# Layer 0 attention: six products of score parts instead of nine, two heads at once in two row tiles

## The chip, the cores and the metric

The kernel runs on one core of a Trainium2 chip. The core has five engines that run side by side and meet through semaphores: TensorE (PE in the rows; its weight loads are PEld), VectorE (DVE), ScalarE (ACT), GpSimd (POOL) and SyncE (SP), whose DMA queue moves most of the data. The metric is the device time of one execution in microseconds (us). The kernel before took 819.64 us, the median of three runs (818.99 to 821.37).

## The reference

Two transformer layers over 16 sequences of 256 tokens, 128 features, all in fp32:

```
xn = layernorm(x)
# layer 0: causal attention, 16 heads of 8, and two of 8 gated experts a token
scores  = einsum('bshi,bthi->bsth', q, k)        # q, v, k = xn @ Wqvk
weights = softmax((scores + causal mask) / sqrt(128), over t)
x = x + einsum('bsth,bthi->bshi', weights, v) @ Wo + top2_experts(xn)
xn = layernorm(x)
# layer 1: retention of 8 heads of 16, and top-p experts
x = x + retention(xn) + top_p_experts(xn)
```

The change lies in the scores of layer 0 and in what makes their operands ready.

## The kernel before

**Precision by parts.** TensorE multiplies bf16 numbers at full rate. A fp32 q or k is therefore split into three bf16 parts, high, middle and low, whose sum is the number. A score of one head is a sum over 8 features; over pairs of parts it becomes a sum over 9 x 8 = 72 rows (`R0`). For it the operands lie as stacks in SBUF: `k_st` holds the three parts of k three times one under the other, `q_st` each part of q three times. Row 73 holds ones in `k_st` and the negated row maxima in `q_st`, so that a product with 73 rows gives the score minus its maximum.

**The preparation** goes through the 16 sequences in a software pipeline: layernorm, transposes, the product with the weights of q and k (`w_q`, `w_k`, in PSUM 128 x 512: 256 columns of q, 256 of k), and the split. ScalarE writes the high parts (`parts0`), VectorE subtracts them from PSUM (`rest0`, line 1042: `qk_rest`), GpSimd first finishes the low parts of the sequence before (`low0`, line 585, a subtraction) and then rounds the middle parts (`middle_parts`, line 591, a cast). SyncE stores the six parts to DRAM (`keep_parts`), and `load_pair` brings them back, half a sequence (8 heads) at a time, as stacks: one transfer for k, whose three parts are read three times, and three for q.

**The slots.** The attention then runs as 64 slots of 4 heads of one sequence (`GPB0` = 4 slots a sequence). The order on each engine is written by hand in its function `slot(g)`; later engines are ahead or behind by whole slots. For slot g:

- TensorE computes the scores twice. Queries on partitions, for the row maxima: for the first 128 queries (`scores_early(g + 3)`, lines 1519 and 1523) and for the last 128, which see twice the keys (`scores_late(g + 3)`, lines 1532 and 1536); lines 1519 and 1532 first put the causal mask into PSUM by a product of a mask with an identity.
- VectorE takes the maxima (`row_max_first`, line 1188; `row_max_second`, line 1193), TensorE turns them (`turn_max`, line 1550), ScalarE negates them, and a small DMA writes them into `q_st` (`move_max`).
- TensorE computes the scores with keys on partitions and the maxima row in (`scores_t(g)`, lines 1568 and 1571), ScalarE takes exponentials of the 128 x 1536 block in one instruction (line 850) into one of two `probs` buffers.
- GpSimd sets what lies beyond the diagonal to zero (`cut_off`, line 667). In slots for which `by_table` holds (24 to 39) TensorE puts a third mask into PSUM instead, and GpSimd does other work.
- TensorE weighs the values one slot later (`weigh(g - 1)`, lines 1588 and 1594; a column of ones gives the denominator), ScalarE evacuates, TensorE transposes back (`turn_out(g - 2)`, line 1689), VectorE divides (lines 1273 and 1275).
- Once a sequence TensorE turns all heads (`turn_heads`) and multiplies by the output weights (`attention_out`, line 1703), and VectorE adds that to x.

Slots 0 to 21 also carry the routing of the experts (VectorE above all: `mark_best`, `take_counts`, the marking of rows and tiles at line 1137; on TensorE `count` and `find_slots`, the lookup products of slot `FIND` = 20). Between slots 31 and 32 stands the whole stage of layer 0's experts (`middle`). After the last slot follow four tail slots (`TAIL0`), in which the transposes for layer 1 begin, and then layer 1, which the change leaves alone.

## Time and profile before

| | before |
|---|---|
| device time, three runs | 818.99, 819.64, 821.37 us |
| the profiled execution: its own time, and its span | 820.98 us, 819.2 us |
| TensorE busy | 740.7 us (90%) |
| TensorE weight loads, beside it | 580.2 us (71%) |
| VectorE busy | 550.8 us (67%) |
| ScalarE busy | 420.4 us (51%) |
| GpSimd busy | 319.6 us (39%) |
| chain of waits that ended last | TensorE 77%, VectorE 7%, issue 4%, DMA 4%, ScalarE 3% |

The span is the time from the first to the last instruction that the profiler recorded; the execution's own time has a little around it. A busy share is a mean over stages with different limits: the preparation (about 0 to 60 us), the slots with routing (about 60 to 157), the other slots up to the experts, the experts of layer 0, the slots after them (to about 325), and layer 1, more than half of the span. In the rows, times are counted from the span's start. A row in time order gives start, duration, engine, line, operation, out<-in, shapes and how many instructions are grouped; brackets at its end give the engine's idle time ahead of it and what released it.

### The profile page before, as it was taken

The page shows a single profiled execution, that of the slowest core. Times are in us where ns is not written, and L with a number is a line of the kernel's source. Part 1 is how long each engine was busy: PE and PEld are TensorE (multiplying, and loading weights), DVE is VectorE, ACT ScalarE, POOL GpSimd, SP SyncE. Part 2 cuts the span into 40 slices and gives each one's busy share as a digit, 9 for nine tenths or more (in the row PEclk, how much of TensorE's full clock was granted, in tenths as well). Part 3 has the DMA queues.
Part 4 walks back from the last instruction along what each step waited for, and adds up shares of the span by engine and source line. Part 5 has one row for each costly group of instructions (what it writes and reads, how often), then busy time and mean ns, then how long its engine had stood idle before and what let it go on. Part 6 is the DMA issues. An engine that isn't in the chain of part 4 may idle for free.

```text
span 819.2 us, 17712 instructions
## 1 busy us (share of the span) xinstructions
PE 740.7 (90%) x6148; PEld 580.2 (71%) x6148; DVE 550.8 (67%) x1059; ACT 420.4 (51%) x788; POOL 319.6 (39%) x408
## 2 busy tenths in 40 slices
PE   3767898998999998788988799999999999999997
PEld 3644556776777666675666588888888888888885
DVE  4955789764567776676987566666666666666565
ACT  4733545555556667866766344444444444444442
POOL 1762547462064866012877364121211121212111
PEclk9986979999999999997999699999999999999999
DMA  5672546332034552001111361212111121212100
GB/s 183 206 227 98 178 155 221 101 120 80 7 109 151 177 160 62 2 2 40 54 54 53 93 146 52 61 44 64 51 41 62 51 63 39 64 49 61 44 14 14
DMA packets 58131, 70.72 MB, mean 86 GB/s; under 512 B 6608, under 2 KB 37840, under 8 KB 58064
## 3 DMA queue, kind: packets, MB, share of 16 engines
q1 hardware_dynamic: 56320, 67.46, 26.9%
q0 software_dynamic: 1024, 2.10, 0.9%
q8 instruction: 42, 0.69, 0.3%
q10 hardware_dynamic: 720, 0.27, 0.1%
q14 instruction: 25, 0.20, 0.1%
HBM read 53.80 MB, written 15.86 MB: 85 GB/s over the span
## 4 chain that ended last, share of the span: by engine, by line
PE 77%; DVE 7%; issue 4%; DMA 4%; ACT 3%; POOL 2%; SPq 1%; ACTq 0%; DVEq 0%
PE ps L1660 23%; PE ps L1881 21%; PE ps L1588 4%; PE ps L1769 3%; PE ps L1571 3%; PE ps L1536 3%; PE ps L1519 2%; PE ps L1568 2%; PE ps L1724 2%; PE ps L1689 1%; PE ps L1594 1%; PE ps L1523 1%; DMA q_st<-m_neg 1%; PE ps L1532 1%; PE ps L1790 1%
## 5 line engine op out<-in xcount | busy, mean ns | idle before, releaser
L934 ACT ACTIVATE f_h<-ps 128x512 fp32r<-128x512 f32 x256 | 152.9, 598 | 197.6 <-PE ps L1660 197.6
L1407 DVE SCALAR_TENSOR_TENSOR f_l<-ps,f_h 128x512 fp32r<-128x512 f32 x256 | 176.1, 691 | 114.6 <-ACT f_h L934 113.5
L1660 PE MATMUL ps<-x_hl,w_h 128*128 (+1 forms) x512 | 201.4, 393 | 0.0
L766 POOL TENSOR_TENSOR acc<-acc,yt 128x512 f32<-128x512 f32 x55 | 70.9, 1289 | 249.9 <-DVE yt L1445 249.9
L850 ACT ACTIVATE probs<-ps 128x1536 f32<-128x1536 f32 x64 | 92.8, 1450 | 69.3 <-PE ps L1571 69.3
L1660 PEld LDWEIGHTS ps<-x_hl,w_h 128*128 128x128 f32 x512 | 96.9, 189 | 19.7
L1881 PE MATMUL ps<-f_l,w_h 128*128 128x512 f32 x256 | 100.0, 391 | 0.3 <-DVE f_l L1407 0.3
L1660 PE MATMUL ps<-x_hl,w_l 128*128 (+1 forms) x256 | 100.1, 391 | 0.0
L1881 PE MATMUL ps<-f_h,w_h 128*128 128x512 f32 x256 | 100.0, 391 | 0.0
L1881 PE MATMUL ps<-f_h,w_l 128*128 128x512 f32 x256 | 99.8, 390 | 0.0
L667 POOL TENSOR_SCALAR_AFFINE_SELECT probs<-probs 128x512 f32<-128x512 f32 x96 | 64.9, 700 | 78.2 <-ACT probs L850 78.0
L1193 DVE TENSOR_REDUCE m<-ps 128x4 f32<-128x1024 f32 x64 | 77.7, 1213 | 5.3 <-PE ps L1536 5.3
L1881 PEld LDWEIGHTS ps<-f_l,w_h 128*128 128x128 f32 x256 | 48.2, 188 | 10.9 <-DVE f_l L1407 1.0
L1881 PEld LDWEIGHTS ps<-f_h,w_h 128*128 128x128 f32 x256 | 48.2, 188 | 10.0
L1881 PEld LDWEIGHTS ps<-f_h,w_l 128*128 128x128 f32 x256 | 48.2, 188 | 10.0
L1660 PEld LDWEIGHTS ps<-x_hl,w_l 128*128 128x128 f32 x256 | 48.4, 189 | 9.6
L1273 DVE RECIPROCAL rden<-ps 128x8 f32<-128x8 f32 x64 | 13.2, 206 | 52.7 <-PE ps L1689 52.4
L1188 DVE TENSOR_REDUCE m<-ps 128x4 f32<-128x512 f32 x64 | 43.6, 681 | 6.1 <-PE ps L1523 6.1
L1588 PE MATMUL ps<-probs,v_ring 128*16 128x256 f32 x512 | 41.3, 395 | 2.2 <-DVE wv_tok L1275 2.2
L1356 DVE TENSOR_TENSOR sc<-ps,upto 128x1024 f32<-128x1024 f32 x32 | 37.7, 1216 | 8.1 <-PE ps L1769 7.9
L1445 DVE SCALAR_TENSOR_TENSOR yt<-ps,b,gate_b 128x512 f32<-128x512 f32 x56 | 41.6, 742 | 1.4 <-PE ps L1881 1.4
L1536 PE MATMUL ps<-k_st,q_st 72*128 72x256 bf16 x256 | 41.3, 286 | 0.0
(227 smaller groups left out, 1390.5 us busy)
## 6 DMA issues: line engine op xcount, KB each, us to landing
gate_b<-gate_rows SPq DMA_DIRECT2D x64, 256.0 KB, 3.2
k_st<-qk_parts SPq DMA_DIRECT2D x32, 288.0 KB
q_st<-qk_parts SPq DMA_DIRECT2D x96, 96.0 KB
qk_parts<-qk_p SPq DMA_DIRECT2D x16, 384.0 KB, 2.6
y_tok<-zero SPq DMA_DIRECT2D x8, 512.0 KB, 3.4
w_raw<-in_w_e SPq DMA_DIRECT2D x16, 256.0 KB, 2.8
x_rows<-xn_ring SPq DMA_DIRECT2D x16, 128.0 KB, 2.3
w_up<-in_w_up SPq DMA_DIRECT2D x8, 256.0 KB, 2.8
```

The costliest lines, as they stand in the source:

```text
L667: nc.gpsimd.affine_select(tiles, tiles, pattern=[[0, GH], [1, P]], compare_op=ALU.is_ge, fill=0.0, base=0, channel_multiplier=-1)\
L766: nc.gpsimd.tensor_tensor(acc[:, :], acc[:, :], yt[:, e % 2, :], ALU.add).then_inc(summed, 1)
L850: nc.scalar.activation(probs[:, at(g, 2), :, :], ps[:, 3:6, :], ACT.Exp, scale=float(D) ** -0.5)\
L934: nc.scalar.activation(r32(f_h[:, m % 4, :]), ps[:, m % 4, :], ACT.Relu).then_inc(f_hi, 1)
L1188: nc.vector.tensor_reduce(m8[:, at(g, 2), :, 0], ps[:, first, :].rearrange("p (h k) -> p h k", h=GH), AX.X, ALU.max).then_inc(early_max, 1)
L1193: nc.vector.tensor_reduce(m8[:, at(g, 2), :, 1], ps[:, first + 1:first + 3, :].rearrange("p c (h k) -> p (c h) k", h=2), AX.X, ALU.max).th ...
L1407: nc.vector.scalar_tensor_tensor(out=r32(f_l[:, m % 4, :]), in0=ps[:, m % 4, :], scalar=0.0, in1=f_h[:, m % 4, :], op0=ALU.max, op1=ALU.su ...
L1445: nc.vector.scalar_tensor_tensor(out=acc[:, :] if e == 0 else yt[:, e % 2, :], in0=ps[:, 4 + e % 2, :], scalar=b2[:, e:e + 1], in1=gate_b[ ...
L1536: last = nc.tensor.matmul(dst(1 + h // 2)[:, h % 2 * S:(h % 2 + 1) * S], qs[0:R0, h, P:S], ks[0:R0, h, :], start=False, stop=True, skip_gr ...
L1588: nc.tensor.matmul(ps_o[32 * h:32 * h + 2 * HD0, :], v_ring[:, u, 0, k * GH + h, :], probs[:, at(g, 2), 1 + h // 2, h % 2 * S:(h % 2 + 1) ...
L1660: last = nc.tensor.matmul(dst, r32(lhs[i]), r32(rhs[j]), start=(k == 0), stop=(k == 2))
L1881: last = nc.tensor.matmul(ps[:, 4 + e % 2, :], r32(w[i]), r32(fs[:, m % 4, :]), start=(c == 0 and k == 0), stop=(c == FC - 1 and k == 2))
```

## The change

**Products.** Of the nine pairs of parts six are kept: high-high, high-middle, middle-high, middle-middle, low-high, high-low. A head's sum has 48 rows, with the row of ones 49. Two heads then lie one under the other in the stacks, at partitions 0 to 48 and 64 to 112 (`HALF`), each in a row tile of TensorE's array of its own; stacks hold half as many columns. The four products of a kind are issued in turns of the two tiles (`u`), and a pair goes to different PSUM banks: late scores and turned scores of the first keys do so by themselves, and the early scores of the one tile alternate with the turned second half of the other (`early`, `turned_second`), with two waits of TensorE on its own products between (`early_left`, `st_right`), so that the tiles never write one bank at once.

**Stored parts.** The six pairs need a stack of k of high, high, middle, middle, low, high and one of q of high, middle, high, middle, high, low. `qk_p` therefore holds nine parts (`PARTS0`), of which three are copies: VectorE copies the high part of k twice in one instruction, and the high part of q once in another, both in `rest0` behind the subtraction. `keep_parts` stores nine parts (0.59 MB a sequence; it was 0.39), and `load_pair` brings a pair in by four transfers of 48 rows, 0.39 MB where it was 0.59.

**Order of a slot.** The scores for the maxima of slot g + 3 and the turned scores of slot g are now one block, `scores(g)`, behind the masks and the transpose of the maxima of slot g + 2; TensorE weighs slot g - 2 instead of g - 1, with three `probs` buffers (`HELD`). ScalarE negates and evacuates ahead of the exponential, not behind it; VectorE takes the late maximum first, then the early one, both of slot g + 2. Division, heads, projection and addition follow later by one or two slots, the tail has six slots, and the products of `FIND` stand ahead of the transposes in their slot.

**PSUM.** The two shared banks are sorted by reader: bank 6 is read by ScalarE (`ps_o`, `ps_m`, `ps_heads`), bank 7 by VectorE (`ps_tok`, `ps_at0`, `ps_slots`, `ps_count`). The slot lookups are first copied to SBUF (`take_slots`), and their evaluation is in two parts (`index_out`, `index_weights`).

VectorE in the preparation, one sequence of the kernel before, in the order in which the instructions stand:

```order
L1042 TENSOR_TENSOR qk_rest<-ps,qk_p 128x512
L1018 BN_STATS stats<-x 128x6 x2
L1029 RECIPROCAL rstd<-std 128x2
L1031 SCALAR_TENSOR_TENSOR shift<-mom,rstd 128x2
L1022 BN_AGGR mom<-stats 128x2 x2
L1037 COPY xT<-ps 128x256
```

The same of the changed kernel:

```order
L1060 TENSOR_TENSOR qk_rest<-ps,qk_p 128x512
L1062 COPY qk_p<-qk_p 128x2x256
L1063 COPY qk_p<-qk_p 128x256
L1036 BN_STATS stats<-x 128x6 x2
L1047 RECIPROCAL rstd<-std 128x2
L1049 SCALAR_TENSOR_TENSOR shift<-mom,rstd 128x2
L1040 BN_AGGR mom<-stats 128x2 x2
L1055 COPY xT<-ps 128x256
```

Two copies stand between the subtraction, which GpSimd waits for, and the statistics of a later sequence; the rest stands as before.

TensorE in a slot that carries the output projection, before (`w_o` the output weights, `ident,m` the transpose of the maxima, `ident,o_ring` that of the weighed values):

```order
L1519 MATMUL ps<-mask_qk,ident_h 128x512
L1523 MATMUL ps<-k_st,q_st 128x128 x4
L1703 MATMUL ps<-w_o,wvn 128x128 x2
L1568 MATMUL ps<-q_st,k_st 128x128 x4
L1571 MATMUL ps<-q_st,k_st 128x256 x4
L1689 MATMUL ps<-ident,o_ring 128x128 x2
L1532 MATMUL ps<-mask_qk,ident_h 128x2x128 x2
L1536 MATMUL ps<-k_st,q_st 128x256 x4
L1550 MATMUL ps<-ident,m 8x128
L1588 MATMUL ps<-probs,v_ring 16x256 x4
L1594 MATMUL ps<-probs,v_ring 16x128 x4
```

Such a slot of the changed kernel, up to the end of the first turns of the two tiles; two more turns of lines 1569 and 1582 and the weighing follow:

```order
L1555 MATMUL ps<-mask_qk,ident_h 128x2x128 x2
L1783 MATMUL ps<-w_o,wvn 128x128 x2
L1770 MATMUL ps<-ident,o_ring 128x128 x2
L1645 MATMUL ps<-ident,m 8x128
L1548 MATMUL ps<-mask_qk,ident_h 128x512
L1573 MATMUL ps<-k_st,q_st 128x256 x4
L1569 MATMUL ps<-k_st,q_st 128x128
L1582 MATMUL ps<-q_st,k_st 128x128
L1569 MATMUL ps<-k_st,q_st 128x128
L1582 MATMUL ps<-q_st,k_st 128x128
L1577 MATMUL ps<-q_st,k_st 128x256 x4
```

The transpose of the maxima (`ident,m`), which stood ahead of the weighing, now stands ahead of the early mask and all scores; the scores of both kinds form one run.

The diff, cut to its core:

```diff
-R0 = 9 * HD0
+HELD = 3
+R0 = 6 * HD0
+HALF = P // 2
+PARTS0 = 9
...
+                sp.wait_ge(qk_twice, 2 * b + 2)
                 sp.wait_ge(qk_lo, b + 1 + CREDIT)
...
             def load_pair(b, half, r):
-                rows = 3 * HD0
-                src = qk_rows[ds(b, 1), 1, :, half].rearrange("o r c -> (o r) c")
-                sp.dma_start(k_st[0:R0, r, :, :].rearrange("p h t -> p (h t)"), src.unsqueeze(1).broadcast_to([rows, 3, 2 * GH * S]))\
-                  .then_inc(stack_in[r], 16)
-                src = qk_rows[ds(b, 1), 0, :, half].rearrange("o (i d) c -> (o d) i c", d=HD0)
-                for j in range(3):
-                    sp.dma_start(q_st[j * rows:(j + 1) * rows, r, :, :].rearrange("p h t -> p (h t)"), src).then_inc(stack_in[r], 16)
+                for u in range(2):
+                    for st, slot, step in ((k_st, 0, 2), (q_st, 5, 1)):
+                        src = bass.AP(qk_parts.tensor, ((b * PARTS0 + slot) * P + (half * 2 + u) * GH) * S,
+                                      [[step * P * S, 2], [H0 * S, 3 * HD0], [1, GH * S]])
+                        sp.dma_start(st[u * HALF:u * HALF + R0, r, :, :].rearrange("p n t -> p (n t)"), src).then_inc(stack_in[r], 16)
...
-                nc.vector.tensor_tensor(qk_rest[:, v % 2, :, :], ps_qk(v % 2).rearrange("p (c t) -> p c t", c=2), qk_p[:, v, :, 0, :], ALU.subtract)\
+                nc.vector.tensor_tensor(qk_rest[:, v % 2, :, :], ps_qk(v % 2).rearrange("p (c t) -> p c t", c=2), qk_p[:, v, 1:6:4, :], ALU.subtract)\
                     .then_inc(qk_res, 1)
+                nc.vector.tensor_copy(qk_p[:, v, 0:5:4, :], qk_p[:, v, 1:2, :].broadcast_to([P, 2, S])).then_inc(qk_twice, 1)
+                nc.vector.tensor_copy(qk_p[:, v, 7, :], qk_p[:, v, 5, :]).then_inc(qk_twice, 1)
...
+            def late(g, u, n):
+                qs, ks = stacks(g, u, n, R0)
+                return nc.tensor.matmul(scores_at(g)(1 + u)[:, n * S:(n + 1) * S], qs[:, P:S], ks[:, :], start=False, stop=True, skip_group_check=True)
...
+            def scores(g):
+                far = plus(g, 3)
+                both = within(far, G0)
...
+                    for n in range(2):
+                        for u in range(2):
+                            last = late(far, u, n)
+                    last.then_inc(late_done, 1)
                 if past(g, 1):
                     pe.wait_ge(exp_done, num(g))
...
+                pe.wait_ge(mrow_in[at(g, 4)], div(g, 4) * 16 + 16)
+                for n in range(2):
+                    if both:
+                        left = early(far, 0, n)
+                    right = turned_second(g, 1, n)
+                if both:
+                    left.then_inc(early_left, 1)
+                right.then_inc(st_right, 1)
+                for n in range(2):
+                    for u in range(2):
+                        turned_first(g, u, n)
+                if both:
+                    pe.wait_ge(early_left, num(far) + 1)
+                pe.wait_ge(st_right, num(g) + 1)
+                for n in range(2):
+                    if both:
+                        right = early(far, 1, n)
+                    left = turned_second(g, 0, n)
+                if both:
+                    right.then_inc(early_done, 1)
+                left.then_inc(st_done, 1)
+
+            def turn_max(g):
+                pe.wait_ge(late_max, num(g) + 1)
+                pe.wait_ge(early_max, num(g) + 1)
...
             def slot(g):
...
+                if past(g, 4) and within(plus(g, -4), G0):
+                    turn_out(plus(g, -4))
+                if within(g, G0) and by_table(g):
+                    mask_t(g)
                 if within(plus(g, 2), G0):
                     turn_max(plus(g, 2))
...
+                if within(plus(g, 3), G0):
+                    mask_early(plus(g, 3))
+                if within(g, G0):
+                    scores(g)
+                if past(g, 2) and within(plus(g, -2), G0):
+                    weigh(plus(g, -2))
```

## Rows read from the trace of the kernel before

**Rows 1.** Time order, ScalarE, exponentials of slots 22, 31, 39 and 63.

```profile
159.21 1.45 ACT L850 ACTIVATE probs<-ps 128x1536 f32<-128x1536 f32 x1 [0.28 <-PE ps L1571]
...
191.38 1.45 ACT L850 ACTIVATE probs<-ps 128x1536 f32<-128x1536 f32 x1 [1.73 <-PE ps L1571]
...
248.00 1.45 ACT L850 ACTIVATE probs<-ps 128x1536 f32<-128x1536 f32 x1 [1.73 <-PE ps L1571]
...
325.10 1.45 ACT L850 ACTIVATE probs<-ps 128x1536 f32<-128x1536 f32 x1 [0.90 <-PE ps L1571]
```

**Rows 2.** Time order, TensorE, one slot with output projection (columns: start, duration).

```profile
285.41 0.39 PE L1519 MATMUL ps<-mask_qk,ident_h 128*128 128x512 bf16 x1
...
285.86 0.66 PE L1703 MATMUL ps<-w_o,wvn 128*128 128x128 f32 x4
286.36 0.39 PE L1568 MATMUL ps<-q_st,k_st 73*128 73x128 bf16 x4
286.58 0.60 PE L1571 MATMUL ps<-q_st,k_st 73*128 73x256 bf16 x4
287.02 0.38 PE L1689 MATMUL ps<-ident,o_ring 128*128 128x128 f32 x2
...
287.46 0.60 PE L1536 MATMUL ps<-k_st,q_st 72*128 72x256 bf16 x4
287.90 0.27 PE L1550 MATMUL ps<-ident,m 128*8 128x128 f32 x1
288.10 0.62 PE L1588 MATMUL ps<-probs,v_ring 128*16 128x256 f32 x8
...
288.88 0.39 PE L1519 MATMUL ps<-mask_qk,ident_h 128*128 128x512 bf16 x1
```

**Rows 3.** Time order, VectorE, the same slot.

```profile
287.44 0.21 DVE L1273 RECIPROCAL rden<-ps 128x8 f32<-128x8 f32 x1 [0.46 <-PE ps L1689]
...
287.82 0.68 DVE L1188 TENSOR_REDUCE m<-ps 128x4 f32<-128x512 f32 x1
288.42 0.48 DVE L1212 BATCH_NORM_STATS2 stats<-x 128x6 f32<-128x128 f32 x2
288.81 1.21 DVE L1193 TENSOR_REDUCE m<-ps 128x4 f32<-128x1024 f32 x1
```

**Rows 4.** Busy time by stage (window, length, PE, PEld, DVE, ACT, POOL, PEclk, DMA, GB/s).

```profile
66.00:114.00 48.00, 41.34 (x381) 26.70 (x382) 32.34 (x62) 21.11 (x33) 21.05 (x31) 0.76 0.43 139
114.00:147.00 33.00, 29.42 (x361) 20.77 (x359) 30.21 (x52) 18.99 (x30) 25.49 (x31) 1.00 0.63 221
```

**Rows 5.** Time order, VectorE and then GpSimd, one sequence of the preparation.

```profile
21.90 0.68 DVE L1042 TENSOR_TENSOR qk_rest<-ps,qk_p 128x512 f32<-128x512 f32 x1
...
23.20 0.62 DVE L1031 SCALAR_TENSOR_TENSOR shift<-mom,rstd 128x2 f32<-128x2 f32 x1
...
24.21 0.67 DVE L1042 TENSOR_TENSOR qk_rest<-ps,qk_p 128x512 f32<-128x512 f32 x1
...
22.65 1.15 POOL L585 TENSOR_TENSOR qk_p<-qk_rest,qk_p 128x512 bf16<-128x512 f32 x1 [0.61 <-DVE qk_rest L1042]
23.75 0.61 POOL L591 CAST qk_p<-qk_rest 128x512 bf16<-128x512 f32 x1
```

**Rows 6.** Busy time of layer 1's score line alone (window, length, PE, PEld, PEclk, DMA, GB/s).

```profile
387.40:389.00 1.60, 1.54 (x48) 1.46 (x48) 1.00 0.51 164
```

**Rows 7.** Time order, VectorE, two casts at the end of the preparation.

```profile
45.26 0.36 DVE L1063 CAST ident_h<-ident 128x128 bf16<-128x128 f32 x1
45.54 0.21 DVE L1063 CAST mask_qk<-tables 128x128 bf16<-128x128 f32 x1
```

**Rows 8.** Time order, VectorE and GpSimd, a slot in the routing.

```profile
133.46 1.72 DVE L1137 TENSOR_TENSOR y_top<-r_s,places 128x512 bf16<-128x512 f32 x2
...
133.78 0.85 POOL L667 TENSOR_SCALAR_AFFINE_SELECT probs<-probs 128x512 f32<-128x512 f32 x1 [1.01 <-ACT probs L850]
```

**Rows 9.** Busy time by stage, the end of the preparation (columns as in rows 4).

```profile
56.00:60.00 4.00, 3.72 (x20) 2.60 (x21) 2.08 (x3) 0.00 (x0) 1.93 (x6) 0.50 0.91 290
```

More of the change, by code:

```diff
@@ L1552, in scores_t @@
-            def scores_t(g):
-                r = at(g, RING)
-                qs, ks = (st[0:R0 + 1, r // 2, (r % 2) * GH:(r % 2) * GH + GH, :] for st in (q_st, k_st))
+                mask_late(g)
+                mask_early(g)
+                for n in range(2):
+                    for u in range(2):
+                        last = late(g, u, n)
+                last.then_inc(late_done, 1)
+                for n in range(2):
+                    last = early(g, 0, n)
+                last.then_inc(early_left, 1)
@@ new lines, in scores_alone @@
+                pe.wait_ge(early_left, num(g) + 1)
+                for n in range(2):
+                    last = early(g, 1, n)
+                last.then_inc(early_done, 1)
+            def scores(g):
+                far = plus(g, 3)
+                both = within(far, G0)
+                if both:
+                    if at(far, RING) % 2 == 0:
+                        pe.wait_ge(stack_in[at(far, RING) // 2], div(far, RING) * 64 + 64)
+                    for n in range(2):
+                        for u in range(2):
+                            last = late(far, u, n)
+                    last.then_inc(late_done, 1)
@@ L1566, in scores_t @@
-                pe.wait_ge(mrow_in[r % 4], div(g, 4) * 16 + 16)
-                for h in range(GH):
-                    nc.tensor.matmul(ps_st(0)[:, h * P:(h + 1) * P], ks[:, h, P:S], qs[:, h, P:S],
-                                     start=not by_table(g), stop=True, skip_group_check=True)
-                for h in range(GH):
-                    last = nc.tensor.matmul(ps_st(1 + h // 2)[:, h % 2 * S:(h % 2 + 1) * S], ks[:, h, 0:P], qs[:, h, :],
-                                            start=not by_table(g), stop=True, skip_group_check=True)
```

363 lines of the change are left out of this document (190 added, 173 removed).

## The prediction

> **What bounds the kernel now.** I read the page first (TensorE leads the chain of waits, and the exponentials of layer 0 wait for its scores), then busy time by stage, then the time order of one slot on each engine, then the preparation.
>
> Layer 0's attention runs as 64 slots. The exponentials of slots 39 and 63 start at 248.00 and 325.10 [rows 1]: 77.10 / 24 = 3.21 us a slot. Within a slot TensorE has no gap [rows 2]; a row's cost is the step to the next row's start. First mask and the first keys' scores 0.45, output projection 0.50 (one slot in four), turned scores 0.66, two transposes and the second mask 0.44, late scores 0.44, turning the maxima 0.20, weighing 0.78: 3.47, or 2.97 without the projection. VectorE spends 0.68 and 1.21 on the two maxima [rows 3]; it waits. Slots 22 to 31, most of which add a third mask, take (191.38 - 159.21) / 9 = 3.57 [rows 1]. From slot 22 on TensorE is the bound.
>
> From 114 to 147 us it is VectorE, 30.21 of 33 us busy with routing beside the maxima [rows 4]. From 66 to 114 nothing is full: TensorE 41.34 of 48 at a mean granted clock of 0.76 [rows 4], so part of the time at the lower of its levels.
>
> The preparation of q and k runs at VectorE's pace, one sequence every 24.21 - 21.90 = 2.31 us [rows 5]. In it the 128x2 step at 23.20 ends (23.82) when GpSimd's subtraction ends (22.65 + 1.15 = 23.80): a step with two SBUF inputs stood still for it.
>
> **Part by part: the scores.** The four score loops are 0.22 + 0.66 + 0.44 = 1.32 of the 2.97 (0.22 of the 0.45, as 128-wide turned scores take). A product with 48 rows instead of 72 costs the same, since I see the steps follow the columns; the gain is that two heads run at once. Layer 1 shows row tiles at work: 48 passes of 16- and 32-row products, 128 columns each, start within 1.60 us [rows 6], 0.033 a pass, where a full-height 128-column transpose takes 0.11. So some three to four run abreast there, and I let two run abreast here: 0.66 instead of 1.32, and 0.08 that I allow for TensorE's two new waits on its own products.
>
> The array's shape now changes three times a slot, not two. The one transpose of the maxima takes 0.20 up to the weighing against 0.11 for one of two, so a change is about 0.1. I charge 0.14 into and out of the row tiles, less the 0.09 no longer paid behind the maxima. TensorE's slot is 2.97 - 0.66 + 0.08 + 0.28 - 0.09 = 2.58, with a quarter of 0.72 for projection and heads 2.76.
>
> But the new order makes a ring as long. Late scores of slot g+3 start. Their last result comes after 0.38 (0.60 in rows 2 less the two steps of 0.11 that fall away), VectorE begins 0.04 later (as 287.44 behind 287.02 + 0.38), its late maximum holds it 1.13 and the early one ends 0.68 after that [rows 3] (they overlap by 0.08: 287.82 + 0.68 against 288.42); 0.07 to TensorE (as from 21.90 + 0.68 to 22.65 [rows 5]), transpose 0.11, mask 0.22, change of shape 0.14, and the next late scores start: 2.77. The projection stands ahead of the transpose and pushes it by some 0.33 in one slot of four: 2.85. **Slots 40 to 63: (3.21 - 2.85) x 24 = 8.6 us less.** Bounds: a ring of 2.60 (changes and handovers free) gives 14, one of 3.15 (twice my charges) 1.5.
>
> Slots 24 to 39 put their third mask (0.44) behind the previous exponential and ahead of the transpose. The scores end 0.91 after the ring's start (0.22 + 0.11 + 0.22 + 0.08 + 0.11, and 0.17 by which 0.39 outlasts its steps), then 0.04, the exponential 1.45 [rows 1], 0.07, mask 0.44, transpose 0.11, mask 0.22, change 0.14: 3.38, with the projection 3.44 against 3.57: **16 x 0.13 = 2.1**. Slots 22 and 23 gain 0.4 each, 0.8. The 64 lookup products of slot 20 move ahead of the wait and fill its idle time: 1, bounds 0 to 2.
>
> Slots 10 to 19 stay with VectorE, whose work there is unchanged: at most 33 - 30.2 = 2.8, I take 2. Slots 0 to 9: at most ten times 0.66; half-clock parts and smaller loads (0.39 MB a pair for 0.59) speak for it, routing waits against: 3.3.
>
> Each exponential is weighed two slots later instead of one, so GpSimd's cut holds nobody. Behind TensorE's wait for the maxima stand mask and scores, and behind those ScalarE's exponential; that is the ring above. The drain at the end is two slots longer, and an evacuation falls behind a table load of ScalarE there: 0.7, bounds 0 to 3. **Score stage: 8.6 + 2.1 + 0.8 + 1 + 2 + 3.3 - 0.7 = 17.1 less.**
>
> **The preparation.** VectorE gets two bf16 copies per sequence (512 and 256 columns), straight behind the subtraction that releases GpSimd. No such copy is in the trace; the nearest are SBUF casts of 128 columns, 0.21 [rows 7]. I take 0.30 and 0.24, which is 0.23 and 0.17 of VectorE's time. The first of those casts took 0.36 with GpSimd at work: such copies stand still too. Who goes first? Two VectorE steps of 512 columns (0.68 each in rows 5) took 1.72, and GpSimd's cut, which came in during the first, ended 134.63 (133.78 + 0.85), not a step later [rows 8]: it went in between, and the second step waited. Here GpSimd asks 0.75 after the subtraction starts (22.65 - 21.90 [rows 5]), while the first copy runs (from 0.60), and the second copy comes at 0.83. So GpSimd's 1.15 goes between. The second copy starts at about 1.80 and frees VectorE at 1.97; then 0.70 as between subtraction and held step now, that step unheld (0.15, a little under a cast), and 0.46 to the end: 3.28 for 2.31. **11 sequences x 0.97 = 10.7**, and 1.2 for the first and the last four, which GpSimd paces.
>
> The Trainium skill (SBUF — State Buffer, "Who interferes with whom") speaks against this change in the same way: VectorE and GpSimd share one pair of ports as an exclusive lock, and a copy in a two-port mode takes it. The Trainium skill (VectorE: DVE Perf Modes, "The TRN2 errata") prices such copies at 58 cycles and a quarter of the columns, an estimate of 0.19 and 0.13; by that the sum would be 1 us lower.
>
> Nine stored parts for six are 0.20 MB more per sequence, which the longer sequence carries. The last three stores (0.59 MB more) gate slot 0, at 290 GB/s [rows 9]: 2.0. **Preparation: 13.9 more**, bounds 6.5 (copies never held, 0.32 a sequence) and 23 (second copy behind both GpSimd steps, 1.8 a sequence).
>
> **Sum.** The profiled execution took 820.98 around a span of 819.2: 820.98 - 17.1 + 13.9 = 817.8. It lies 1.3 over the median, 819.64; so 816.5, and I say 816.
>
> **Rivals.**
> 1. The copies are not held. For it: hundredths separate GpSimd's request from the second copy. Against: rows 8. 816 - 7 = 809.
> 2. Slower: the second copy waits for GpSimd's subtraction and its cast, which stand next to each other (22.65 to 24.36 [rows 5]), 1.8 a sequence: 816 + 9 = 825. It decides from 1.5 a sequence on. Against: in rows 8 the waiting step went next.
> 3. The row tiles don't run abreast. Scores stay at 1.32: ring 0.22 longer, masked slots 0.66: 24 x 0.22 + 16 x 0.66 = 16 later, and 2 in the early slots: 834. Against: rows 6. The Trainium skill (TensorE: Matmul & The Clock Gate, "Measured speedup vs the span model") has four row tiles at 3.07 to one; rows 6 give 48 x 0.11 / 1.60 = 3.3, near it. By such a rate two tiles would give 1.5, the late scores 0.07 more, some 3 us in all.
> 4. The clock. TensorE idles about 0.2 a slot more than before, and from 66 to 114 the mean grant was 0.76 at 86% busy [rows 4]. At 1.2 GHz the 2.58 of a slot would be 5.2; ten slots cost 17: 833. Against: 1.00 at 89% from 114 to 147.
> 5. The ring is 2.60: 810.
>
> **How the numbers follow.** Less than 0.3% (2.5 us) can't be told from no change. Forecast 0.52 (its own range 811 to 822: faster 0.32, same 0.14, slower 0.06), rivals 1 and 5 0.15 and 0.05 (faster), rivals 2, 3 and 4 0.16, 0.07 and 0.05 (slower). Faster 0.52, same 0.14, slower 0.34. The range leaves out rivals 3 and 4 and a little on either side: 806 to 827.
>
> **What would show it.** Right: slot 0's exponential starts 12 to 14 us later; a sequence of the preparation takes about 3.3, and its second copy is stretched; slots 40 to 63 take 2.8 to 2.9, TensorE idle ahead of the maxima's transpose and released there by VectorE; products of a pair start within hundredths. Wrong: sequences near 2.6 (rival 1) or over 3.8 (rival 2), products of a pair one behind the other (rival 3), a granted clock under 0.9 from 114 us on (rival 4).

## The result, and the profile after

The changed kernel took 914.35 us (median of ten runs) against 821.14 for the kernel before: a ratio of 1.1139, interval 1.1105 to 1.1173. The forecast was 816 in a range of 806 to 827. It was wrong in sign, by 98 us.

The page of the changed kernel (span 912.8 us) says in two lines where to look: busy time by engine, and the shares of the chain that ended last.

```profile
PE 747.6 (82%) x6148; PEld 548.8 (60%) x6148; DVE 564.2 (62%) x1090; ACT 419.0 (46%) x804; POOL 316.8 (35%) x408
PE 59%; DMA 17%; DVE 6%; SPq 6%; issue 5%; ACT 4%; POOL 3%; ACTq 0%; DVEq 0%; POOLq 0%
```

No engine has much more work than before; 17% of the chain now runs through transfers (DMA), which had 4% of it. What TensorE waited for from 200 to 410 us (columns: us in total, times, longest):

```profile
PE ps L1569 <- DMA q_st<-m_neg: 35.9, 15, 5.2
```

Line 1569 is the first early product behind the wait for the row of maxima. The kernel before waited 2.1 us for that row from 160 us to the end of its slots.

The exponentials of slots 22, 31, 39 and 63, time order, ScalarE, answer to [rows 1]:

```profile
202.26 1.45 ACT L870 ACTIVATE probs<-ps 128x1536 f32<-128x1536 f32 x1 [0.61 <-PE ps L1582]
...
240.02 1.45 ACT L870 ACTIVATE probs<-ps 128x1536 f32<-128x1536 f32 x1 [0.61 <-PE ps L1582]
...
304.45 1.45 ACT L870 ACTIVATE probs<-ps 128x1536 f32<-128x1536 f32 x1 [0.61 <-PE ps L1582]
...
409.55 1.45 ACT L870 ACTIVATE probs<-ps 128x1536 f32<-128x1536 f32 x1 [0.44 <-PE ps L1582]
```

Slots 40 to 63 take (409.55 - 304.45) / 24 = 4.38 us; before 3.21, forecast 2.85. SyncE's queue and TensorE ahead of one of those exponentials, slot 44's, time order (a SyncE row's duration is how long the issue held its queue):

```profile
314.38 0.67 SPq L444 DMA_DIRECT2D k_st<-qk_parts  x1
...
317.35 0.60 SPq L444 DMA_DIRECT2D q_st<-qk_parts  x1
318.00 0.54 SPq L483 DMA_DIRECT2D q_st<-m_neg  x1
...
328.59 0.26 PE L1569 MATMUL ps<-k_st,q_st 48*128 48x128 bf16 x1 [5.19 <-DMA q_st<-m_neg]
```

Slot 44's row of 2 KB is issued at 318.00, and TensorE goes on at 328.59, 10.6 us later, after 5.19 us of nothing. Just ahead of that row the queue had taken four stack loads, the first and the last of which are shown. Busy time by stage of that wait and of the two stages of [rows 4] (window, length, PE, PEld, DVE, ACT, POOL, PEclk, DMA share, GB/s):

```profile
324.00:328.00 4.00, 0.00 (x0) 0.00 (x0) 1.04 (x1) 0.00 (x0) 1.99 (x3) 0.81 0.13 45
...
66.00:114.00 48.00, 26.67 (x228) 10.98 (x224) 22.73 (x37) 12.85 (x19) 8.49 (x14) 0.60 0.31 103
114.00:147.00 33.00, 20.53 (x229) 10.82 (x228) 20.25 (x41) 12.21 (x21) 13.90 (x21) 0.74 0.33 114
```

While TensorE and ScalarE wait, transfers move 45 GB/s, and the sixteen DMA engines are busy to 0.13, two sixteenths. For a pair's loads (four of 96 KB, 0.39 MB) that makes 8 to 9 us for two slots, and 2 x 4.38 is 8.8. The granted clock fell too: 0.60 where it was 0.76, and 0.74 where it was 1.00. In these windows TensorE was busy for 26.67 and 20.53 us, where it had been for 41.34 and 29.42. With the loads spread (experiment 1) the clock is 0.71 and 0.99 there, so the fall in the second window is a consequence of the waits, and so is most of that in the first.

Where the time went, from start to start of exponentials (us; the third column is the first experiment below):

| | before | after | loads spread | forecast, against before |
|---|---|---|---|---|
| start to slot 0 | 67.53 | 82.08 | 70.57 | +13.9 |
| slots 0 to 21 | 88.48 | 116.08 | 93.69 | -6.3 |
| slots 21 to 39, with the experts | 91.99 | 106.29 | 91.41 | -2.9 |
| slots 39 to 63 | 77.10 | 105.10 | 68.13 | -8.6 |
| slot 63 to the end | 494.1 | 503.25 | 503.3 | +0.7 |
| span | 819.2 | 912.8 | 827.1 | |

### The profile page after: what moved, and what is told of

The parts are those of the page before. It is cut to its first block, busy times and chain, and to the rows that moved or that the text cites. A ratio compares the mean times of both kernels' runs of the same rounds, so it can differ in the third digit from the quotient of the medians.

```text
span 912.8 us, 17922 instructions
## 1 busy us (share of the span) xinstructions
PE 747.6 (82%) x6148; PEld 548.8 (60%) x6148; DVE 564.2 (62%) x1090; ACT 419.0 (46%) x804; POOL 316.8 (35%) x408
## 4 chain that ended last, share of the span: by engine, by line
PE 59%; DMA 17%; DVE 6%; SPq 6%; issue 5%; ACT 4%; POOL 3%; ACTq 0%; DVEq 0%; POOLq 0%
PE ps L1737 21%; PE ps L1962 19%; DMA q_st<-m_neg 13%; SPq L444 5%; PE ps L1850 3%; DMA qk_parts<-qk_p 2%; PE ps L1805 1%; PE ps L1662 1%; ACT probs L870 1%; DMA rb<-in_rb 1%; PE ps L1555 1%; PE ps L1569 1%; PE ps L1770 1%; PE ps L1871 1%; DVE m L1218 1%
## 5 line engine op out<-in xcount | busy, mean ns | idle before, releaser
L681 POOL TENSOR_SCALAR_AFFINE_SELECT probs<-probs 128x512 f32<-128x512 f32 x96 | 58.7, 635 | 150.3 <-ACT probs L870 150.3
L1569 PE MATMUL ps<-k_st,q_st 48*128 48x128 bf16 x256 | 39.1, 238 | 55.5 <-DMA q_st<-m_neg 55.1
L1569 PEld LDWEIGHTS ps<-k_st,q_st 48*128 48x128 bf16 x256 | 21.5, 102 | 77.3 <-issue 59.6
L1555 PE MATMUL ps<-mask_qk,ident_h 128*128 128x256 bf16 x128 | 30.0, 324 | 31.1 <-DMA q_st<-qk_parts 15.5
L838 ACT ACTIVATE m_neg<-ps 8x128 bf16<-8x128 f32 x64 | 17.0, 266 | 81.0 <-PE ps L1645 80.6
```

Source lines behind the costliest of these rows:

```text
L681: nc.gpsimd.affine_select(tiles, tiles, pattern=[[0, GH], [1, P]], compare_op=ALU.is_ge, fill=0.0, base=0, channel_multiplier=-1)\
L1555: nc.tensor.matmul(scores_at(g)(c).rearrange("p (h k) -> p h k", h=2)[:, :, P:S], ident_h[:, :], mask_qk[:, :].unsqueeze(1).broadcast_to([ ...
L1569: return nc.tensor.matmul(scores_at(g)(0)[:, h * P:(h + 1) * P], qs[:, 0:P], ks[:, 0:P], start=False, stop=True, skip_group_check=True)
```

## The experiments

**1. The loads, with the outer dimension changed.** The source of a load is two blocks of 24 rows; the two dimensions change places, in both stacks alike.

```diff
-                                      [[step * P * S, 2], [H0 * S, 3 * HD0], [1, GH * S]])
+                                      [[H0 * S, 3 * HD0], [step * P * S, 2], [1, GH * S]])
```

> The changed kernel, with the two outer dimensions of the stack loads' source exchanged: 24 rows outside and 2 blocks inside, instead of 2 outside and 24 inside. Same bytes, same four transfers a pair; the rows of both stacks are permuted alike. Theory A (transfers whose source has an outer dimension of 2 run on 2 of the 16 DMA engines: 0.39 MB a pair at the 49 GB/s that the trace of after shows is 8 us for two slots, and the maxima's rows queue behind): the loads pass 150 GB/s, slots 40 to 63 take 2.7 to 2.9 us instead of 4.38, the time is 810 to 830 us. Theory B (the maxima's row, now on two partitions, is what is slow): no change, 905 to 920. Theory C (SyncE's issue time for four transfers of 48 rows): no change, 905 to 920. Theory D (the new order of a slot is a long ring): slots stay over 4 us.

Measured: 828.79 us (median of five runs), ratio to before 1.0083, interval 1.0047 to 1.0119. Exponentials of slots 39 and 63, a stage in which loads run, and the two stages of [rows 4]:

```profile
255.67 1.45 ACT L870 ACTIVATE probs<-ps 128x1536 f32<-128x1536 f32 x1 [0.60 <-PE ps L1582]
...
323.80 1.45 ACT L870 ACTIVATE probs<-ps 128x1536 f32<-128x1536 f32 x1 [0.44 <-PE ps L1582]
...
292.00:293.00 1.00, 1.00 (x15) 0.46 (x14) 0.95 (x5) 0.70 (x4) 1.00 (x3) 1.00 1.05 316
...
66.00:114.00 48.00, 29.75 (x324) 14.84 (x320) 29.24 (x57) 18.54 (x29) 17.73 (x27) 0.71 0.36 110
114.00:147.00 33.00, 24.61 (x341) 13.91 (x338) 30.45 (x48) 17.91 (x29) 20.70 (x29) 0.99 0.54 192
```

2.84 us a slot, 316 GB/s, and TensorE's clock at 1.00 (a DMA share of 1.05 shows that shares of a single microsecond are rough). One line of the access pattern gives back 86 of the 94 us, in every stretch ahead of slot 63 and in none behind. Theories B, C and D fall: the row still goes to two partitions, SyncE still issues four loads, the order is the new one.

**2. The row of maxima in two transfers.** Each of 4 rows to one partition; the loads as in the changed kernel.

```diff
-                sp.dma_start(q_st[R0:R0 + HALF + 1:HALF, r // 2, (r % 2) * 2:(r % 2) * 2 + 2, :]
-                             .rearrange("u n (t q) -> u (n t) q", t=TB),
-                             m_neg[:, r % 4, :]).then_inc(mrow_in[r % 4], 16)
+                for u in range(2):
+                    sp.dma_start(q_st[R0 + u * HALF:R0 + u * HALF + 1, r // 2, (r % 2) * 2:(r % 2) * 2 + 2, :]
+                                 .rearrange("o n (t q) -> o (n t) q", t=TB),
+                                 m_neg[u * GH:(u + 1) * GH, r % 4, :]).then_inc(mrow_in[r % 4], 16)
...
```

> The changed kernel, with the maxima's row written by two transfers of 4 rows, each to one partition, instead of one to two partitions; the stack loads as in after. Theory A: the rows still queue behind the loads, and there is one more transfer to issue: 905 to 925 us. Theory B: most of the loss goes, 820 to 850. Theory C (SyncE's issue time): slower by a transfer of 0.6 us a slot, 930 to 950.

Measured: 910.78 us, one run. The row's shape is not what costs.

**3. The row from ScalarE's queue.** It no longer stands behind the loads in SyncE's queue.

```diff
-                if within(plus(g, 2), G0):
-                    move_max(plus(g, 2))
...
                 nc.scalar.activation(m_neg[:, at(g, 4), :], ps_m, ACT.Copy, scale=-1.0).then_inc(mneg_done, 1)
+                act.wait_ge(mneg_done, num(g) + 1)
+                r = at(g, RING)
+                act.dma_start(q_st[R0:R0 + HALF + 1:HALF, r // 2, (r % 2) * 2:(r % 2) * 2 + 2, :]
+                              .rearrange("u n (t q) -> u (n t) q", t=TB),
+                              m_neg[:, r % 4, :]).then_inc(mrow_in[r % 4], 16)
```

> The changed kernel, with the maxima's row issued from ScalarE's queue instead of SyncE's, so that it does not stand behind the stack loads in one queue; the loads as in after. Theory A with the queue alone (the loss is the row's waiting in order, not the loads' rate): 820 to 850 us. Theory A with the rate (a pair's loads take 8 us for two slots whatever the row does): slots 40 to 63 take 3.9 to 4.1 on average, 880 to 905 us. Theory B: 905 to 920.

Measured: 901.24 us, one run, on the slow side of the range for the rate; slots 40 to 63 take 4.36 us, as before this edit (expected 3.9 to 4.1). TensorE's longest wait from 280 to 410 us has a new name:

```profile
PE ps L1571 <- DMA q_st<-qk_parts: 25.8, 10, 4.0
```

With the row out of the way TensorE waits for the loads themselves. So the wait for the row, which the trace of the changed kernel names, is where the delay shows; its cause is the rate of the loads.

**4. The reverse: the kernel before with an outer dimension of 3.**

```diff
-                sp.dma_start(k_st[0:R0, r, :, :].rearrange("p h t -> p (h t)"), src.unsqueeze(1).broadcast_to([rows, 3, 2 * GH * S]))\
+                sp.dma_start(k_st[0:R0, r, :, :].rearrange("p h t -> p (h t)"), src.unsqueeze(0).broadcast_to([3, rows, 2 * GH * S]))\
                   .then_inc(stack_in[r], 16)
-                src = qk_rows[ds(b, 1), 0, :, half].rearrange("o (i d) c -> (o d) i c", d=HD0)
                 for j in range(3):
-                    sp.dma_start(q_st[j * rows:(j + 1) * rows, r, :, :].rearrange("p h t -> p (h t)"), src).then_inc(stack_in[r], 16)
+                    src = qk_rows[ds(b, 1), 0, j * HD0:(j + 1) * HD0, half].rearrange("o d c -> (o d) c")
+                    sp.dma_start(q_st[j * rows:(j + 1) * rows, r, :, :].rearrange("p h t -> p (h t)"), src.unsqueeze(0).broadcast_to([3, HD0, 2 * GH * S]))\
+                      .then_inc(stack_in[r], 16)
```

> The kernel before, with its stack loads' sources written so that the threefold repetition is the outer dimension, instead of 24 or 8 rows: same bytes, same four transfers a pair, the parts pair up as before. Theory A: 3 of 16 DMA engines, some 73 GB/s by the 49 that two give, 0.59 MB a pair is 8 us for two slots: slots 40 to 63 take 4.0 to 4.5 us instead of 3.21, the time is 870 to 920 us. Theories B, C and D: no change, 815 to 825 us.

Measured: 913.61 us, one run: the kernel before gets as slow as the changed one without any of the change. Slots 40 to 63 take 4.57 us, a little over the 4.0 to 4.5 expected. In a stage in which loads run:

```profile
332.00:334.00 2.00, 2.00 (x14) 1.20 (x16) 1.43 (x6) 1.45 (x1) 0.36 (x1) 0.50 0.19 80
```

0.19 is three sixteenths, and 80 GB/s is 27 each; two gave 45. The traces show the division in another way too, by how often a stack load's landing writes its semaphore: 3 times in the changed kernel, 4 times here, 13 times in experiment 1 (a few of these records are missing), which is once more than 2, 3 and 12. With that the cause of 86 of the 94 us is settled.

**5 to 8. What is left: 8 us where a gain was forecast.** All four start from experiment 1 (span 827.1) and are single runs. Seventeen runs of the kernel before, taken beside experiments 9 to 12, lay between 816.21 and 824.58 us, so these readings go by stretches of the traces and not by whole times.

**5.** The preparation without VectorE's copies; four stores a sequence write the repeated parts instead:

```diff
-                nc.vector.tensor_copy(qk_p[:, v, 0:5:4, :], qk_p[:, v, 1:2, :].broadcast_to([P, 2, S])).then_inc(qk_twice, 1)
-                nc.vector.tensor_copy(qk_p[:, v, 7, :], qk_p[:, v, 5, :]).then_inc(qk_twice, 1)
...
+                for dst, parts in ((to[:, 1:4], qk_p[:, v, 1:4, :]), (to[:, 5:7], qk_p[:, v, 5:7, :]), (to[:, 7:9], qk_p[:, v, 5:9:3, :]),
+                                   (to[:, 0:5:4], qk_p[:, v, 1:2, :].broadcast_to([P, 2, S]))):
+                    sp.dma_start(dst, parts).then_inc(qk_stored[v], 16)
```

> The kernel of the first run (loads with 24 rows outside), without VectorE's two copies a sequence: the twice and thrice needed high parts are stored from one place by extra transfers, four a sequence instead of one, with the same bytes written to DRAM. Theory P (the copies cost what is left of the preparation's loss): a sequence goes from 2.43 on average back to 2.33 to 2.40 us, and slot 0's exponential starts at 68 to 69.5 instead of 70.57. Rival (the larger stores at the end of the preparation cost it): sequences get shorter, but slot 0 stays at 70 to 71. Rival 2 (SyncE issues four transfers a sequence and falls behind): slot 0 later than 71.5.

Measured: 835.35 us, slot 0's exponential at 77.11: the second rival. The first six sequences take 2.31 to 2.47 us, about as in the kernel before; the later ones take 2.6 to 3.5, and from 30 to 57 us ScalarE waits 11.8 us for stores to land (7.3 in experiment 1). So slot 0 says nothing here on the copies; experiment 11 does.

**6.** The tail of ScalarE, with the table load and what follows it one slot later:

```diff
-                if num(g) == G0 - 1:
+                if num(g) == G0:
                     deviation1(1, EARLY)
-                if num(g) == G0:
+                if num(g) == G0 + 1:
                     act.wait_ge(rstd_ready, 2 * B + 2)
                     normalise(0, 0)
```

> The kernel of the first run, with ScalarE's table load and square root of the tail one slot later, behind the evacuation of slot 61's values, and the first normalisation behind that of slot 62's. From slot 63's exponential to the end the first run took 503.3 us, before 494.1. Theory T (evacuations stand behind other work in ScalarE's queue in the tail, and each holds TensorE's next transposes): 498 to 501 us. Rival (the tail is long because weighing and division come later by a slot or two, whatever ScalarE's order): 502 to 504 us.

Measured: 825.54 us; from slot 63's exponential to the end 823.8 - 326.57 = 497.2 us, 6.1 less than in experiment 1 and just under the range of theory T. In ten kernels with the old order of this tail the stretch took 501.7 to 503.4, and in experiment 9, with the new one, 498.6: the order is worth 3 to 6 us. ScalarE, TensorE and the stage up to layer 1's first products (338.91, and 337.44 with the new order), first in experiment 1:

```profile
325.26 1.28 ACT L909 ACT_TABLE_LOAD   x1
...
326.69 0.37 ACT L844 ACTIVATE o_ring<-ps 128x256 f32<-128x256 f32 x1
327.20 0.45 PE L1777 MATMUL ps<-ident,wv_tok 128*128 128x128 f32 x1 [2.66 <-ACT o_ring L844]
...
323.80:338.91 15.11, 10.00 (x73) 5.84 (x68) 4.14 (x21) 7.71 (x18) 3.77 (x6) 0.58 0.11 40
```

and with the tail reordered:

```profile
327.91 0.38 ACT L844 ACTIVATE o_ring<-ps 128x256 f32<-128x256 f32 x1
328.44 0.30 PE L1777 MATMUL ps<-ident,wv_tok 128*128 128x128 f32 x1 [1.13 <-ACT o_ring L844]
...
326.57:337.00 10.43, 6.04 (x70) 3.68 (x66) 4.21 (x21) 7.17 (x17) 3.75 (x6) 0.97 0.13 46
```

The table load had stood ahead of the evacuation of slot 61, on which TensorE's next transposes wait. TensorE idled 2.66 us where it now idles 1.13, and behind that the granted clock was 0.58, near the lower of its two levels, where it is now 0.97.

**7.** One row tile for both heads (the scores of the upper tile's heads are left out):

```diff
-                return (st[u * HALF:u * HALF + rows, r // 2, r % 2 * 2 + n, :] for st in (q_st, k_st))
+                return (st[0:rows, r // 2, r % 2 * 2 + n, :] for st in (q_st, k_st))
```

> The kernel of the first run, with both heads of a pair read from the lower row tile, so that no two products can run abreast; the other heads' scores are left out (the same heads are computed twice). Theory R (the row tiles run abreast, and TensorE is nearly full in slots 40 to 63): each pair costs its second product's columns again, 4 of 256 and 4 of 128 columns, some 0.65 us a slot: slots 40 to 63 take 3.3 to 3.5 instead of 2.84 us, the masked slots 3.8 to 4.1 instead of 3.42, the time is 850 to 865 us. Rival (VectorE's maxima bound the slot, and TensorE's time hides behind them): slots 40 to 63 stay under 3.1 us.

Measured: 848.18 us; slots 40 to 63 take 3.15, between the two ranges, the masked slots 3.92 instead of 3.40. TensorE's early and turned products, in experiment 1 and then in one row tile:

```profile
292.54 0.22 PE L1569 MATMUL ps<-k_st,q_st 48*128 48x128 bf16 x1
292.54 0.22 PE L1582 MATMUL ps<-q_st,k_st 49*128 49x128 bf16 x1
292.60 0.22 PE L1569 MATMUL ps<-k_st,q_st 48*128 48x128 bf16 x1
```

```profile
300.10 0.22 PE L1569 MATMUL ps<-k_st,q_st 48*128 48x128 bf16 x1
300.16 0.22 PE L1582 MATMUL ps<-q_st,k_st 49*128 49x128 bf16 x1
300.22 0.22 PE L1569 MATMUL ps<-k_st,q_st 48*128 48x128 bf16 x1
```

Two row tiles do run abreast: a pair starts together and costs one product's 0.06. They are worth 0.31 us a slot, not the 0.65 that I expected: from the first late score to the weighing TensorE takes 1.44 us in one tile and 0.92 in two, 0.52 less. Not all of that reaches the slot: in two tiles the ring of the maxima is the longer one (experiment 12).

**8.** VectorE's routing steps two slots later, and TensorE's lookup products one (the marking of rows, spread up to `FIND`, moves a little with them):

```diff
-FIND = 20
+FIND = 21
...
-                if n == COUNT + 2:
+                if n == COUNT + 4:
                     index_in()
-                if n == COUNT + 3:
+                if n == COUNT + 5:
                     mark_tiles()
```

> The kernel of the first run, with VectorE's step that waits for GpSimd's placing two slots later (and the two behind it), and the 64 lookup products a slot later. Theory Q (in the new order no maximum is taken ahead, so a wait in VectorE's queue stops the very next exponential): slots 8 and 9 take 11 to 13 us instead of 17.3, slots 20 and 21 (with the lookup moved, 20 to 22) lose 2 us, and slot 22's exponential starts 4 to 8 us earlier than 168.36. Rival (VectorE's work fills these slots, and what is saved at slot 8 comes back by slot 20): under 2 us earlier.

Measured: 822.03 us; slot 22's exponential at 163.10 for 168.36, though slot 0 was 1.2 later: 6.5 us over slots 0 to 22. VectorE at the step that waits for GpSimd, in experiment 1 and then moved:

```profile
101.81 0.69 DVE L1143 TENSOR_REDUCE r_s<-r_a 128x64 f32<-128x512 f32 x1 [5.82 <-POOL r_b L644]
...
103.75 1.22 DVE L1218 TENSOR_REDUCE m<-ps 128x4 f32<-128x1024 f32 x1
```

```profile
100.32 1.23 DVE L1218 TENSOR_REDUCE m<-ps 128x4 f32<-128x1024 f32 x1 [0.27 <-PE ps L1573]
...
103.05 0.69 DVE L1143 TENSOR_REDUCE r_s<-r_a 128x64 f32<-128x512 f32 x1 [0.22 <-POOL r_b L644]
```

VectorE had waited 5.82 us with the next maximum behind it; now it takes that maximum first. Slots 8 and 9 together fall from 17.3 to 5.6 us (11 to 13 expected), but slots 10 and 11 give 9.6 back (16.2 for 6.7): the routing steps are work that has to be done, and slots 8 to 11 gain 2.2. The larger part, 4.2 us, comes from slots 20 to 22 (11.8 for 16.1), with the lookup products. These on TensorE, in experiment 1 and then moved:

```profile
156.20 3.76 PE L1759 MATMUL ps<-of_tile,y_top 128*128 128x80 bf16 x64 [2.35 <-POOL of_tile L653]
```

```profile
156.09 2.46 PE L1759 MATMUL ps<-of_tile,y_top 128*128 128x80 bf16 x64
```

They had waited 2.35 us for GpSimd, ahead of the transpose of the maxima.

**9. All of it.** Experiments 6 and 8 on top of 1, and SyncE's wait for the last stores moved behind the first two rows of maxima:

```diff
-            for v in range(4):
-                sp.wait_ge(qk_stored[v], 16 * (B // 4 + 1))
...
             for n in range(2):
                 move_max((0, n))
+            for v in range(4):
+                sp.wait_ge(qk_stored[v], 16 * (B // 4 + 1))
+            for n in range(2):
                 load_pair(1, n, 2 + n)
...
                     act.wait_ge(st_done, num(g) + 1)
+                    if known(g) and num(g) == 0:
+                        for v in range(4):
+                            act.wait_ge(qk_stored[v], 16 * (B // 4 + 1))
```

> The kernel of the first run with the two that helped (ScalarE's tail order, routing steps later), and with SyncE's wait for the stored parts moved from ahead of the first two maxima's rows to behind them (ScalarE's first exponential then waits for the stores itself). By the traces of the single runs 827.1 - 6.1 (tail) - 6.5 (routing) is a span of 814.5; the moved wait adds 1 to 4 if the rows don't stand behind the stores on the DMA engines anyway: 811 to 816 us, ratio to before 0.988 to 0.996. Rival (what is saved early is lost at VectorE in slots 10 to 20, and the tail's saving does not add up): 818 to 823 us.

Measured: 815.68 us (median of twelve runs), ratio to before 0.9959, interval 0.9931 to 0.9987; span 813.9. The savings add up to 13.2 us, near what the single runs gave, but not part by part: slots 0 to 22 give 7.6, the tail 4.7, slot 0's start 0.6. The version is 0.4% faster than the kernel before, by the interval 0.1 to 0.7.

**10. That moved wait alone**, by the lines shown under 9.

> The kernel of the first run with that moved wait alone. Theory S (SyncE's wait for the landing of the last stores, 67.72, holds the first row, whose maxima were negated at 62.00): slot 0's exponential starts at 66 to 68.5 instead of 70.57. Rival (the row's packets queue behind the stores' on the DMA engines, so nothing is won): 69.5 to 71.

Measured: 824.54 us, slot 0's exponential at 68.72 for 70.57. SyncE's queue in experiment 1 and here:

```profile
67.72 0.60 SPq L483 DMA_DIRECT2D q_st<-m_neg  x1
```

```profile
61.94 2.92 SPq L480 DMA_DIRECT2D q_st<-m_neg  x2
```

The rows leave 5.8 us earlier, and 1.85 of it arrives, just outside the range: between the two theories. Slot 0's start also moves with the preparation ahead of it, so the stretch from VectorE's last subtraction to slot 0's exponential says it better: 14.9 us in the kernel before, 16.4 to 17.4 in six kernels with spread loads, the copies and the old place of the wait, 15.0 here and 14.9 in experiment 9. That the rest of the 5.8 is the row behind the stores on the DMA engines is likely and not shown.

**11. The copies in the other order.**

```diff
-                nc.vector.tensor_copy(qk_p[:, v, 0:5:4, :], qk_p[:, v, 1:2, :].broadcast_to([P, 2, S])).then_inc(qk_twice, 1)
                 nc.vector.tensor_copy(qk_p[:, v, 7, :], qk_p[:, v, 5, :]).then_inc(qk_twice, 1)
+                nc.vector.tensor_copy(qk_p[:, v, 0:5:4, :], qk_p[:, v, 1:2, :].broadcast_to([P, 2, S])).then_inc(qk_twice, 1)
```

> The kernel of the first run with VectorE's two copies of a sequence in the other order, the shorter first, so that the second one starts some 0.06 us earlier after the subtraction. Theory L (whichever comes first, the second copy or GpSimd's subtraction, which starts 0.75 to 0.77 after VectorE's, goes first, and the other waits): no second copy of the middle sequences is held at 1.2 us, they all take 2.43. Rival (being held depends on something else, as the sequence's parity): as many held as in the changed kernel, about every second.

Measured: 825.36 us; all middle sequences take 2.43 us, and no copy is held: in all of them the second copy starts 0.02 to 0.11 us ahead of GpSimd's subtraction. A pair of copies here, time order, VectorE:

```profile
23.73 0.21 DVE L1062 COPY qk_p<-qk_p 128x256 bf16<-128x256 bf16 x1
23.86 0.28 DVE L1063 COPY qk_p<-qk_p 128x512 bf16<-128x512 bf16 x1
```

For comparison two sequences of the changed kernel, VectorE and then GpSimd, which also answer to [rows 5]:

```profile
21.37 0.68 DVE L1060 TENSOR_TENSOR qk_rest<-ps,qk_p 128x512 f32<-128x512 f32 x1
...
22.17 1.19 DVE L1063 COPY qk_p<-qk_p 128x256 bf16<-128x256 bf16 x1
...
24.53 0.68 DVE L1060 TENSOR_TENSOR qk_rest<-ps,qk_p 128x512 f32<-128x512 f32 x1
...
25.33 0.22 DVE L1063 COPY qk_p<-qk_p 128x256 bf16<-128x256 bf16 x1
...
22.12 1.15 POOL L599 TENSOR_TENSOR qk_p<-qk_rest,qk_p 128x512 bf16<-128x512 f32 x1 [0.61 <-DVE qk_rest L1060]
...
25.30 1.27 POOL L599 TENSOR_TENSOR qk_p<-qk_rest,qk_p 128x512 bf16<-128x512 f32 x1 [1.46 <-DVE qk_rest L1060]
```

At 22.17 the copy comes 0.05 behind GpSimd and stands still until GpSimd is done (1.19); at 25.33 it comes 0.03 behind, takes 0.22, and GpSimd's step is longer by 0.12 (1.27). Theory L holds in one direction: a copy that starts ahead of GpSimd goes first, here and in the eight sequences of the changed kernel and of experiment 1 in which it did, and starting it 0.07 earlier settles it for all. For a copy that starts 0.03 to 0.05 behind, the recorded starts don't tell: 11 of 22 such copies in those two kernels were held, at the same distances as the others.

**12. Half of the late maximum.**

```diff
-                nc.vector.tensor_reduce(m8[:, at(g, 2), :, 1], ps[:, first + 1:first + 3, :].rearrange("p c (h k) -> p (c h) k", h=2),
+                nc.vector.tensor_reduce(m8[:, at(g, 2), :, 1], ps[:, first + 1:first + 3, :].rearrange("p c (h k) -> p (c h) k", h=2)[:, :, 0:P],
```

> The kernel of the first run with the late maximum taken over the first half of the keys, 512 columns instead of 1024 (the other keys are left out of the maximum). Theory V (in slots 40 to 63 the ring through VectorE's maxima and TensorE's own work are nearly equal, 2.77 against 2.69, which is 2.77 less the 0.08 that TensorE idles ahead of the transpose): slots without extra work take 2.66 to 2.70 instead of 2.77 us. Rival 1 (VectorE alone sets the slot): 2.2 to 2.4. Rival 2 (TensorE alone): 2.77.

Measured: 814.81 us; most plain slots take 2.65 to 2.68 us instead of 2.77 (theory V). With half a microsecond less on VectorE a slot loses 0.1: ring and TensorE's own work are within 4% of each other. (Of the 14 us by which the whole run is shorter, 6.8 come from slots 8 to 19, where VectorE also routes, and 3.7 from slots 40 to 63.)

## Why the prediction was wrong

**The step that failed** is in the slots' loads: "smaller loads (0.39 MB a pair for 0.59) speak for it". I priced the loads by their bytes and counted them as a gain, in one clause. The access pattern stood in the diff, two blocks outside and 24 rows inside, and I did not ask how a transfer is divided among the DMA engines. By experiments 1 and 4 that is the outer dimension's to decide: at 45 GB/s a pair's loads take some 8.7 us, two slots of 4.38 where I had 2.85, and in all it is worth 86 us; no rival of mine had a transfer in it, though the chain of waits before already had 4% of them. The Trainium skill (DMA: Bandwidth & Descriptors, "Why a DMA increments its semaphore by 16 and not by 1") has the rule: the number of engines is the largest up to 16 that divides the slowest dimension of both sides, and they are the lowest-numbered. The Trainium skill (DMA: Bandwidth & Descriptors, "Rules for kernel authors") adds that an outer dimension under 16 confines the transfer to at most that many. The rows agree: 0.13 and 45 GB/s with 2, 0.19 and 80 GB/s with 3. So do the writes to the semaphores: 2, 3 and 12 are the largest such divisors of 2 and 48, of 3 and 72 or 24, and of 24 and 48. Which engines they were no run shows.

**The preparation: right in sum, by luck.** Slot 0 came 14.55 us later, 13.9 were forecast. Of that 11.5 goes with the loads again (82.08 against 70.57), 9.3 of it behind the last subtraction: SyncE could not issue the last three stores before 65.16, behind loads of which one held its queue for 4.53 us, and they held it for 9.27 (with the loads spread: 59.00, and 2.85). The queue of the changed kernel:

```profile
57.01 4.53 SPq L444 DMA_DIRECT2D k_st<-qk_parts  x1
...
65.16 9.27 SPq L435 DMA_DIRECT2D qk_parts<-qk_p  x3
```

What I had reasoned from, the second copy held in all of 11 sequences (3.28 us each), came in 7 of 16 in the changed kernel and 4 of 16 in experiment 1. From the first subtraction to the last, experiment 1 takes 2.6 us more than the kernel before, not 11.9; the last one starts 1.1 later, since the first came 1.4 earlier. The copies' own durations were right (0.28 and 0.22 us for 0.30 and 0.24). The direction of [rows 8] was right, the moment undecided: rival 1 said "hundredths separate" the two, and the forecast should have been a mixture. The term for the larger stores, 2.0, had the size right: with the loads spread slot 0 is 3.0 late, 1.9 of it behind the last subtraction. Its mechanism is not borne out: from the end of the last store's issue to the row of maxima behind it are 5.9 us, before 5.8; what came later is the issue (59.00 for 56.36, and 2.85 us long for 1.86).

**The slots from 22: right, the experts' stage apart.** With the loads spread, slots 40 to 63 take 2.84 us for the 2.85 forecast, the masked ones 3.40 for 3.44, and 9.0 us are gained between slots 39 and 63 for 8.6. The ring of VectorE's maxima is the bound as worked out (TensorE idles 0.08 ahead of the transpose); TensorE's own slot is 2.69 where I had 2.58. Rival 3 falls (experiment 7). Between slots 21 and 39 only 0.6 is gained for 2.9: the slots give 2.2, and the stage of the experts between slots 31 and 32 takes 32.9 us for 31.3. Other kernels with spread loads have it at 31.8 to 32.9; why it differs is open.

**Slots 0 to 21: wrong side.** Forecast 6.3 less, measured 5.2 more with the loads spread: slots 1 to 7 gain 2.7, slots 8 to 11 lose 3.1, slots 12 to 19 lose 1.9, and slots 20 and 21 lose 2.9, where the lookup was to gain 1. I saw that mask, scores and exponential stand behind the wait for the maxima, and used it for the ring alone. In the order before, the turned scores of slot g stood in TensorE's queue behind the transpose of the maxima of slot g + 1; now the block of slot g stands behind that of slot g + 2, so every wait in VectorE's queue stops the next exponential, and so do the lookup products ahead of that transpose. With both moved (experiment 8) slots 0 to 21 take 88.3 us, as before (88.5).

**The drain: too small.** Forecast 0.7 with bounds of 0 to 3, measured 9.2 (6 to 9: 501.7 to 503.4 us in ten kernels with this tail, 494.1 and 495.8 in two with the one before). I had seen that "an evacuation falls behind a table load" and charged it once; but each evacuation releases the next transposes, and the clock fell behind the pauses. 3 to 6 us of it are ScalarE's order (experiment 6); the rest is open.

**The clock** (rival 4) did fall, to 0.74 from 114 to 147 us, as a consequence of waits for transfers; with the loads spread it was 0.99 there. The price of that rival, 17 us, does not follow from its own figures: ten slots of 5.2 instead of 2.58 would be 26.

## What to carry to other kernels

Price a changed transfer by its access pattern, not by its bytes: look at the outer dimension of both sides, and read the DMA share of a stretch in sixteenths. When a wait names a small transfer, look at what was issued ahead of it, and move that small transfer elsewhere to see whether the wait gets a new name. When an order takes away a slot's slack, go through every wait in the queue that now has none, and through the tail, where each link releases the next.

## What the runs showed of the hardware that was not expected

- A load whose source had an outer dimension of 2 ran at 45 GB/s with a DMA share of 0.13, one with 3 at 80 GB/s and 0.19, one with 24 at 316 GB/s (bytes and rows the same for 2 and 24). TensorE waited up to 5.2 us for a 2 KB transfer issued behind the first kind, 10.6 us after its issue.
- Issuing is held too: SyncE's queue mostly took 0.6 to 0.8 us for a load, and 4.5 us for one behind four others with an outer dimension of 2. That these had not drained is likely and not shown.
- VectorE's copy and GpSimd's subtraction exclude each other: a copy that started 0.02 us or more ahead took its 0.22 to 0.29 us, and of those that started 0.03 to 0.05 us behind half took 0.22 and half 1.2.
- Two row tiles of 48 rows start a pair of products within 0.02 us. In one tile the products of a slot take 1.44 us from the first to the weighing, in two 0.92: a gain of a good third, not a half. What takes the rest back was not tested; TensorE's waits on its own products stand between the turns.
